# The first index query group, split in four parts and partly moved between the transposes

## The diff under test

`index_queries` takes a range of parts; the semaphore that tells of the group's end is raised with the fourth part alone. Of group 0, part 0 stands behind the transposes of tile 6, part 1 behind those of tile 8 and in front of the second half of the index keys, parts 2 and 3 behind those keys, where the whole group stood.

```diff
-            def index_queries(j):
+            def index_queries(j, lo=0, hi=4):
 
                 pe.wait_ge(s_iqw[j], 16)
                 pe.wait_ge(s_xc, NT + 1 if j >= 2 else 1)
                 out = ps[:, IQB[j], :].rearrange("p (n a h r) -> p n h a r", n=2, a=2, h=2)
-                for k in range(4):
+                for k in range(lo, hi):
                     for c in range(HC):
                         last = mm(out[:, k // 2, k % 2], iqw[:, j, c, k * P:(k + 1) * P], xoT[:, c, :], c == 0, c == HC - 1)
-                last.then_inc(s_iq, 1)
+                if hi == 4:
+                    last.then_inc(s_iq, 1)
...
             index_keys(0)
-            for t in range(5, NT + 1):
+            for t in (5, 6):
                 transposes(t)
+            index_queries(0, 0, 1)
+            for t in (7, 8):
+                transposes(t)
+            index_queries(0, 1, 2)
             index_keys(1)
-            index_queries(0)
+            index_queries(0, 2, 4)
             index_queries(1)
```

## What the kernel has to compute

```python
xn = _layernorm(x)                                   # x: 1024 x 512
# attention, index branch: which 128 keys each query may see
iq = (xn @ idx_wq_w).reshape(b, s, IDX_H, IDX_D)     # 16 heads x 128
ik = xn @ idx_wk_w                                   # 1024 x 128
iw = xn @ idx_weights_w * IDX_H ** (-0.5)
idx_scores = einsum('bqn,bnqk->bqk', iw, relu(einsum('bqnd,bkd->bnqk', iq, ik))) * IDX_D ** (-0.5)
_, topk_idx = top_k(where(causal, idx_scores, -inf), 128)
# attention with the mask of topk_idx, 32 heads; then
x + attention * silu(ffn(xn))
```

## The kernel as it stood

| | before |
|---|---|
| time, median of 3 | 193.75 us (193.68 to 193.83) |
| time of the profiled execution | 193.81 us |
| span of the profiled execution, slowest core | 192.0 us (cores 190.8 to 192.0) |
| TensorE matmul busy | 179.2 us (93%) |
| VectorE busy | 153.0 us (80%) |
| ScalarE busy | 128.2 us (67%) |
| chain that ended last, share of TensorE | 76% |
| granted TensorE clock of the cores | 0.998 to 1.0 |

### Profiler output for the unedited kernel

The page is one execution under the profiler, slowest core; times in us unless marked ns, Lnnn a source line. Parts: engine busy times, 40 slices in busy tenths (PEclk is TensorE's granted clock), DMA queues, the critical chain, the costliest instruction groups (busy, mean ns, idle before and its releaser), DMA issues.

```text
span 192.0 us, 4193 instructions; the slowest of 8 cores (190.8 to 192.0 us)
## 1 busy us (share of the span) xinstructions
PE 179.2 (93%) x1499; PEld 143.2 (75%) x1499; DVE 153.0 (80%) x372; ACT 128.2 (67%) x281; POOL 49.3 (26%) x54
## 2 busy tenths in 40 slices
PE   6867789999999999989899899999999999999993
PEld 6744449998889999964232789898898887789662
DVE  2589947219999999999999638978899899989753
ACT  2145824128887277879989889799986876578610
POOL 8000000000000091299897345543700000000000
PEclk9999999999999999999999999999999999999999
DMA  6999956998995029969433040000000000000001
GB/s 137 292 290 387 374 193 255 372 327 197 336 331 213 0 73 329 288 229 286 196 126 120 29 126 0 3 2 0 3 2 3 0 3 0 2 3 2 3 0 55
DMA packets 7668, 26.83 MB, mean 140 GB/s; under 512 B 1248, under 2 KB 2528, under 8 KB 6496
## 3 DMA queue, kind: packets, MB, share of 16 engines
q1 hardware_dynamic: 7648, 26.56, 42.5%
HBM read 26.17 MB, written 0.39 MB: 138 GB/s over the span
## 4 chain that ended last, share of the span: by engine, by line
PE 76%; ACT 10%; DVE 7%; DMA 4%; issue 2%; SPq 0%; ACTq 0%
PE ps L962 66%; PE ps L1209 9%; DMA xreg<-in_x 4%; ACT Qh L496 2%; DVE small L731 2%; ACT treg L496 1%; ACT ireg L620 1%; ACT treg L615 1%; PE ps L1229 1%; ACT xreg L510 1%; PE ps L987 1%; DVE Sm L905 1%; ACT Wc L496 1%; DVE xreg L750 0%; DVE pairw L946 0%
## 5 line engine op out<-in xcount | busy, mean ns | idle before, releaser
L496 ACT ACTIVATE treg<-ps 128x384 f16<-128x384 f32 (+4 forms) x56 | 26.8, 501 | 9.8 <-PE ps L1209 6.3
L905 DVE CUSTOM_DVE_ANT_0 Sm<-ps,xreg 128x128 f32<-128x128 f32 (+7 forms) x32 | 24.0, 752 | 6.3 <-PE ps L962 4.5
L661 ACT ACTIVATE treg<-Sm,nmax 128x128 f32<-128x128 f32 (+7 forms) x32 | 24.7, 772 | 4.0 <-PE ps L1209 3.4
L928 DVE TENSOR_TENSOR treg<-ps,treg 128x384 f16<-128x384 f32 (+3 forms) x48 | 25.8, 546 | 1.3 <-ACT treg L496 1.2
L1209 PE MATMUL ps<-ident,treg 128*128 128x128 f32 x144 | 22.5, 277 | 0.2 <-ACT treg L661 0.2
L962 PEld LDWEIGHTS ps<-Vhl,treg 128*128 128x128 f16 x432 | 17.3, 98 | 5.5 <-issue 4.4
L962 PE MATMUL ps<-Vhl,treg 128*128 128x64 f16 x432 | 19.7, 193 | 0.5 <-DVE On L913 0.5
L873 DVE MAX8 top<-acc 128x8 f32<-128x1024 f32 x16 | 19.6, 1226 | 0.5
L875 DVE MATCH_REPLACE8 acc<-top,acc 128x1024 f32<-128x1024 f32 x16 | 19.3, 1208 | 0.0
L962 PE MATMUL ps<-KTh,Qh 128*128 128x512 f32 (+3 forms) x48 | 19.1, 398 | 0.0
L962 PE MATMUL ps<-KTl,Qh 128*128 128x512 f32 (+3 forms) x48 | 17.7, 368 | 0.0
(11 more groups left out here) (178 smaller groups left out, 366.2 us busy)
## 6 DMA issues: line engine op xcount, KB each, us to landing
ireg<-in_iqw SPq DMA_DIRECT2D x4, 1024.0 KB, 15.0
hreg<-in_headw SPq DMA_DIRECT2D x4, 1024.0 KB, 9.7
ireg<-in_vow SPq DMA_DIRECT2D x5, 576.0 KB, 10.9
spare<-in_vow SPq DMA_DIRECT2D x5, 576.0 KB, 12.1
xreg<-in_x SPq DMA_DIRECT2D x4, 512.0 KB, 9.4
pairw<-in_pairw SPq DMA_DIRECT2D x4, 512.0 KB, 11.4
hreg<-in_vow SPq DMA_DIRECT2D x3, 576.0 KB, 7.9
xreg<-in_WbT SPq DMA_DIRECT2D x1, 1024.0 KB, 14.3
```

The source lines that it names most:

```text
L496: return nc.scalar.activation(out, in_, ACT.Copy)
L661: nc.scalar.activation(Pr[i % 2][:, 0:n], Sm2[i % 2][:, 0:n], ACT.Exp, bias=nmax[:, i:i + 1], scale=-1.0, accum_out=den[:, i:i + 1]).then_ ...
L905: V.tensor_tensor_reduce(Sm2[i % 2][:, 0:n], src, mrep[:, mask_at(b):mask_at(b) + n], -SCALE, 3.0e38, ALU.add, ALU.min, nmax[:, i:i + 1]). ...
L928: V.tensor_tensor(PTl[:, n % NBUF, 0:nb * P], ps[:, BANK["turn", n], 0:nb * P], PTh[:, n % NBUF, 0:nb * P], ALU.subtract).then_inc(s_lo, 1)
```

## Timing with the edit

New time over old: 0.9916, so faster.

| | before | after |
|---|---|---|
| time, median of 7 | 193.75 us (193.67 to 194.16) | 192.09 us (191.74 to 193.34) |
| ratio, 95% interval | | 0.9916 [0.9889, 0.9943] |
| time of the profiled execution | 193.81 us | 191.74 us |
| spans of the cores | 190.8 to 192.0 us | 189.0 to 189.9 us |
| TensorE matmul busy, slowest core | 179.2 us (93%) | 179.4 us (94%) |

The work is the same, the kernel is 1.66 us shorter (by the interval, 1.1 to 2.2 us). Prediction: 192.15 us.

A forecast was written before the change was run, and what follows sets the result against it. In-order TensorE was taken as the bound, except for two holes: moving 1.81 us into them, less 0.1 to 0.25 us delay and 0.05 us lost later, gave 193.75 - 1.6 = 192.15 us, range 191.7 to 193.0.

The forecast's parts named there:

- TensorE's stream is the bound from the second keys on: From the second index keys at 24.59 us, TensorE's waits chain to 83.6 us; the shift should reach the end nearly whole.
- a hole of 0.8 us: TensorE's waits before tiles 7 and 8's transposes and second keys: 0.81 and 0.78 us, each holding some 0.95 us of issue.
- the keys start 0.1 to 0.25 us later: Second index keys: transposes of tiles 7 and 8 within 0.1 us of before, keys at most 0.15 us later.
- 0.05 us is lost behind them: Behind the four query groups: 0.05 us taken off for slots between engines that don't close.
- 1.55 to 1.7 was forecast: End of the four query groups: 1.81 us moved less 0.1 to 0.25, so 1.55 to 1.7 us earlier.
- the weights are there: Group 0's weights, needed by about 21.8 us instead of 28; the first load should be there by 19.4.
- The strongest way to the other side: Slowest core's first load lands after 24.5 us, keys start 2.8 us later, about 194.7 us; slower by over 0.2% 0.05.

## Afterwards

### Why the prediction was right

The main cause of the measured 1.66 us: TensorE, which bounds the kernel, had stood idle twice in this stage, 0.81 and 0.78 us, each time waiting for ScalarE's copies of transposed tiles; two of the four parts of the first query group (group 0), 0.89 us each, now run in those holes, and all that follows comes 1.78 us earlier on the slowest core. The change and six other kernels show it, by the ratio to the kernel before, by the length of the stage from tile 5's transposes to the first index head, and by the way that was left from that head to the start of the last piece of the chain that ended last:

| kernel | ratio | stage on the slowest core, us | on all eight cores | from the first head to the last piece, us |
|---|---|---|---|---|
| before | 1 | 21.45 | 21.04 to 21.47 | 147.15 |
| two parts in the two holes (the change) | 0.9916 | 19.67 | 19.56 to 19.68 | 147.09 |
| one part in the first hole | 0.9967 | 20.56 | 20.46 to 20.69 | 147.09 |
| one part in the first, two in the second | 0.9907 | 19.40 | 19.39 to 19.67 | 147.12 |
| queries left behind, half of each hole filled with extra transposes | 0.9995 | 21.46 | 21.04 to 21.46 | 147.13 |
| the change, and 0.87 us of extra transposes behind group 0 | 0.9952 | 20.53 | 20.44 to 20.55 | 147.13 |
| the change, and 1.75 us of them | 0.9994 | 21.42 | 21.31 to 21.46 | 147.16 |
| two parts ahead of tile 5's transposes, no hole there (stage counted from these parts) | 0.9971 | 20.99 | 20.99 to 21.00 | 147.13 |

Point by point:

- **That TensorE's stream is the bound from the second keys on, so that a shift of it reaches the end whole.** Right: whatever the stage took, from 19.40 to 21.46 us, from the first index head to the last piece of the chain it was 147.09 to 147.16 us in all eight kernels, and 1.75 us of extra transposes put in behind group 0 brought the time back to a ratio of 0.9994.
- **That a hole of 0.8 us between the ends and starts of the records holds 0.95 us of issue slots, enough for a part of 0.90.** Right: from tile 5's transposes to the keys it is 3.74 us on the slowest core of both kernels. The part itself was put a little too high: 14.45 us for 128 instructions counts the flight of the last one. From start to start the 128 take 42.30 - 28.09 = 14.21 us, 0.111 each, so a part is 0.89 us and two are 1.78, which is all of what the stage lost. The Trainium skill, "Perfetto Trace Analysis", section "Tensor Engine Instruction (MATMUL, LD_WEIGHTS)", says that the profile's end of a matmul is computed from the instruction's size and not observed, while its start is that of the data prefetch; by that, idle time counted from ends is not the room for more work, and the trace agrees: 0.89 us of work went into 0.78 us of shown idle time at no delay.
- **That the keys start 0.1 to 0.25 us later, and that 0.05 us is lost behind them.** This term was mis-sized: the delay was 0.00 us on the slowest cores, nothing was lost later, and the stage is 1.78 us shorter where 1.55 to 1.7 was forecast. So the forecast of 192.15 us came within 0.06 us of the measured 192.09 partly by luck: the stage gave 0.1 to 0.2 us more than forecast, and the median of the times 0.12 less than the stage. That second difference lies within the interval of 1.1 to 2.2 us, and its cause stays open. Two of seven executions took 193.3 us, each with one core late (below); without them the median is 192.05, so that they account for 0.04 us of it.
- **That the weights are there.** Right: landed at about 18.5 us, first used at 21.4. The strongest way to the other side, a first load later than 24.5 us on the slowest core, did not come: no core's trace has a wait in front of the moved parts.
- **Not foreseen:** the first hole is not the same on all cores. One core had been read. In the kernel before, three cores (0, 3 and 4) have 0.39 to 0.41 us where the other five have 0.80 to 0.81. On those three ScalarE began its copies of tiles 5 and 6 at 0.70 to 0.73 us after the start of their transposes, on the five at 1.12 to 1.13 us, because the copy of index keys in front of them started later (21.49 us on core 1, 20.38 on core 0). A part of 0.89 us does not fit into the short hole at no cost. On core 1 of the kernel after, where the copies began early too (0.70 us), the transposes of tiles 7 and 8 came 22.22 - 20.45 = 1.77 us after those of tile 5, where they had come 21.59 - 20.16 = 1.43 us after them on core 0 of the kernel before: 0.34 us later. Which cores are early changes from one execution to the next (core 0 is late in the kernel after, at 21.27 - 20.15 = 1.12 us), so cores of one kind are compared, and not cores of one number. The stage of the early cores went from 21.05 to 19.57 us, a gain of 1.48. In the kernel before those three had spans of 190.8 to 191.1 us against 192.0 on the slowest core, which decides, so that the smaller gain there did not show in the time.

The rows of an early core, before (core 0) and after (core 1):

```profile
20.16 1.04 PE L987 MATMUL ps<-ident,xreg 128*128 128x128 f32 x8
...
20.86 1.08 ACT L496 ACTIVATE treg<-ps 128x512 f32<-128x512 f32 x2
21.59 1.12 PE L987 MATMUL ps<-ident,xreg 128*128 128x128 f32 x8 [0.39 <-ACT treg L496]
```

```profile
20.45 1.04 PE L987 MATMUL ps<-ident,xreg 128*128 128x128 f32 x8
21.33 1.06 PE L962 MATMUL ps<-xoT,ireg 128*128 128x128 f32 x8
22.22 1.04 PE L987 MATMUL ps<-ident,xreg 128*128 128x128 f32 x8
```

Why does the engine not fill such a hole itself? The Trainium skill, "TensorE: Matmul & The Clock Gate", section "Step-by-step: what each phase is for", says that TensorE pulls only weight loads ahead, and that matmuls stay in program order. The trace agrees: in the kernel before, the weights of group 0 lay ready from about 18 us (issued at 4 to 5 us, 13.6 us to landing), `xoT` since long before (its copy out of PSUM started at 7.38 us), and the first of its matmuls started at 28.09 us, behind both holes.

### What to carry to other kernels

Where an in-order engine is the bound, look for short waits on another engine's turn-around, and put independent work of about that length into them, cut fine enough that a piece fits: two pieces in two holes earned all of their 1.78 us, while the same two in one lump ahead of the waits earned 0.46, because ScalarE, which does the copies, then stood idle for 1.21 us and most of the waiting came back. Count the room from start to start of the instructions and not from the records' ends. Stop when the holes are full: a third piece of 0.89 us added 0.1 us in the mean of the cores. And read the hole on every core, as the slowest one decides.

### What was not expected of the hardware

- A transpose of 128 x 128 fp32 is one instruction of 0.109 us, an fp32 matmul of the same shape two of 0.111 us each, all counted from start to start: sixteen transposes took 31.48 - 29.73 = 1.75 us and eight 0.87, and 128 matmul instructions took 14.21 us.
- Single cores lose about 1.9 us in some executions. In the profiled execution of the kernel with three parts moved, core 0 spans 191.1 us while the others span 189.1 to 189.7. It lost its time ahead of the change: its transposes of tile 5 start at 21.95 us, those of the others at 19.66 to 20.46. The windows of that core from 9 to 15 us (length, TensorE busy, granted clock, DMA share, GB/s) and its timeline:

```profile
9.00:12.00 3.00, 1.10 (x10) 1.00 0.98 221
12.00:15.00 3.00, 3.00 (x11) 0.50 1.02 395
```

```profile
11.65 1.66 PE L987 MATMUL ps<-ident,xreg 128*128 128x128 f32 x8 [1.90 <-DVE xreg L750]
...
13.11 3.63 PE L962 MATMUL ps<-wearly,xoT 128*128 128x344 f32 x8
```

TensorE waited 1.90 us for the first normalised rows, and then ran at half its clock (1.2 GHz) from 12 to 15 us: eight matmuls in 3.63 us. The wait alone does not account for the lower clock. On core 1 of the kernel before, TensorE waited 1.86 us at the same place and was busy for 1.14 of the 3 us from 9 to 12 us, and its granted clock stayed at 1.00 from 12 to 15 us. Why this core and this execution was not tried. Two of the seven executions of the kernel after have the same sign, one core with a granted clock of 0.991 and a span of 191.5 us. The change is not its cause: of the executions of the kernel before that were timed beside the six experiments, 10 of 27 and 6 of 19 have a core with a granted clock of about 0.99 too.
